# First GNN layer: the last of each group's eight source-row tiles read by one-hot matmul instead of an indirect gather

## The diff under test

For groups 4 to 403 GpSimd issues seven gathers instead of eight; the source rows of the eighth tile come from TensorE. The 12500 rows of 16 features stand in SBUF as 500 columns (4 chunks of 125 partitions) of 25 rows each, as two fp32r tables, `node_hi` and the remainder `node_lo`. An edge's source is a column and a row in it. The columns of the tile's 128 edges are loaded across 125 partitions (`col_b`), VectorE compares them with the lane numbers (`hot_c`, four chunks of 125x128), and TensorE multiplies these one-hots with the tables, eight matmuls of 400 columns into `ps_n`, in the PSUM bank of `ps_a`. VectorE masks the 25 rows with the row number (`picked`) and sums over them into the tile's place in `xg`. The bias half of that tile's row is set to zero once, and `b2` is added to its edge matrix by one more matmul of 256 columns. Column numbers are computed by GpSimd in the setup and by VectorE in the second group, and the tables are loaded and split in groups 1 and 2.

```diff
+DENSE = (0, 1, 2, 3)
...
+        self.KN, self.KP, self.KR = 4, 125, 25
...
@@ setup, gpsimd
+            for i, (g0, n) in enumerate(chunks):
+                pool.tensor_scalar(col[0:n, i, :], flt[1][i][:, T - 1::T], 1.0 / S.KR, 0.5 / S.KR - 0.5,
+                                   ALU.mult, ALU.add).then_inc(col_step, 1)
+            for move in (WHOLE, -WHOLE):
...
@@ layer0
-    ps_a = ps("ps_a", [P, W, 3, D])
+    ps_all = ps("ps_a", [P, 512])
+    ps_a = ps_all[:, 0:W * 3 * D].rearrange("p (w a o) -> p w a o", w=W, a=3)
+    ps_n = ps_all[:, W * 3 * D:W * 3 * D + KR * D]
...
+    def dense(r, lap):
+        return r in DENSE and not (isinstance(lap, int) and lap == 0)
...
@@ layer0, sync
+                    if dense(r, lap):
+                        i = DENSE.index(r) % 2
+                        need(sp, q["col_free"], count(r, lap) - 2)
+                        sp.dma_start(col_b[i][:, :], k.col_rows[bass.ds(g, 1), :].broadcast_to([KP, P])
+                                     ).then_inc(q[f"col_in{i}"], 16)
...
@@ layer0, gpsimd
-                    for t in range(T):
+                    for t in range(T - 1 if dense(r, use) else T):
@@ layer0, tensor
+                            if with_b2:
+                                last = pe.matmul(to, k.ones[0:1, :],
+                                                 k.b2_oi[0:1, :, :].rearrange("a o i -> a (o i)"),
+                                                 start=False, stop=True)
...
+                def gather_dense(g, r, n):
+                    pe.wait_ge(q["hot_c_ready"], n)
+                    pe.wait_ge(q["node_ready"], 1)
+                    need(pe, q["ps_a_free"], g - 1)
+                    for c in range(KN):
+                        for a, table in enumerate((node_hi, node_lo)):
+                            pe.matmul(ps_n, hot_c[DENSE.index(r) % 2][:, c, :],
+                                      table[:, c * KR:(c + 1) * KR, :].rearrange("p r f -> p (r f)"),
+                                      start=(c == 0 and a == 0), stop=(c == KN - 1 and a == 1),
+                                      skip_group_check=True)
...
                     if ahead or g + 2 < G:
                         turn(g + 2)
+                    todo, r1, lap1 = later(g, r, lap, 1)
+                    if todo:
+                        gather_dense(g, r1, count(r1, lap1))
                     if ahead or g >= 1:
                         scatter(g - 1, 1 - s)
@@ layer0, vector
                     for t in (2 * u, 2 * u + 1):
-                        v.wait_ge(xg_in[r][t], 16 * (lap + 1))
+                        if t == T - 1 and dense(r, lap):
+                            v.wait_ge(q["dense_x"], count(r, lap))
+                        else:
+                            v.wait_ge(xg_in[r][t], 16 * (lap + 1))
...
+                def one_hot_columns(r, lap):
+                    n, i = count(r, lap), DENSE.index(r) % 2
+                    v.wait_ge(q[f"col_in{i}"], 16 * ((lap - 1) * (ND // 2) + (DENSE.index(r) // 2 + 1)))
+                    for c in range(KN):
+                        last = v.tensor_scalar(hot_c[i][:, c, :], col_b[i][:, :], lane[0:KP, c:c + 1], None,
+                                               ALU.is_equal)
+                    last.then_inc(q["hot_c_ready"], 1)
+                    v.wait_ge(q["hot_c_ready"], n)
+                    v.sem_inc(q["col_free"], 1)
+
+                def pick_rows(g, r, n):
+                    v.wait_ge(q["scattered"], g)
+                    v.scalar_tensor_tensor(
+                        picked[:, :, :], k.iota[:, 0:KR].unsqueeze(2).broadcast_to([P, KR, D]),
+                        node_row[:, bass.ds(g + 1, 1)], ps_n.rearrange("p (r f) -> p r f", f=D),
+                        ALU.is_equal, ALU.mult).then_inc(q["picked_ready"], 1)
+                    v.wait_ge(q["picked_ready"], n)
+                    v.tensor_reduce(xg[r][:, T - 1, 0:D], picked[:, :, :].rearrange("p r f -> p f r"), X, ALU.add
+                                    ).then_inc(q["dense_x"], 1)
...
                     msg_lo(g, s)
                     if ahead or g + 3 < G:
                         edges_lo(g + 3)
+                    todo, r2, lap2 = later(g, r, lap, 2)
+                    if todo:
+                        one_hot_columns(r2, lap2)
+                    todo, r1, lap1 = later(g, r, lap, 1)
+                    if todo:
+                        pick_rows(g, r1, count(r1, lap1))
                     if ahead or g >= 1:
                         add_window(g - 1)
```

More of the change, by code:

```diff
@@ L39 @@
 HI = 2 * HR
+WHOLE = float(3 << 22)
 LN_EPS = 1e-5
@@ L136, in __init__ @@
         assert self.LC <= 512 and HI * self.LO <= n + P
+        self.KN, self.KP, self.KR = 4, 125, 25
+        assert self.KN * self.KP * self.KR == n
         self.FP = 125
@@ L161, in build @@
                   for t in range(TABLES)]
+        k.col_rows = nc.dram_tensor("col_rows", (S.G, P), f32, kind="Internal").ap()
         k.q_rows = nc.dram_tensor("q_rows", (P * S.QB, 3 * P), bf16, kind="Internal").ap()
@@ L180, in build @@
         k.b1 = sb("b1c", [P, 2], f32)
-        k.W2_io = sb("W2io", [P, 2, 256], f32)
         k.W2 = sb("W2s", [P, 2, 256], f32)
+        k.b2_oi = sb("b2_oi", [1, D, D], f32)
         k.bias = sb("biasb", [P, D], f32)
@@ L244, in setup @@
         perm = [[sb(f"perm{w}{i}", [n, T, P], i16) for i, (g0, n) in enumerate(chunks)] for w in "ds"]
+        col = sb("col", [P, CH, P], f32)
         lohi = sb("lohi", [P, CH, 2], f32)
@@ L272, in setup @@
         h_ready, stored = sem("h0_ready"), sem("rows_stored")
+        col_step = sem("col_step")
         nodes = NodesIn(nc, S, k, sem, c)
@@ L299, in _ @@
                              perm[0][i][:, :, :].rearrange("g t p -> g (t p)")).then_inc(rows_out, 16)
+            sp.wait_ge(col_step, 3 * CH)
+            for i, (g0, n) in enumerate(chunks):
+                sp.dma_start(k.col_rows[g0:g0 + n, :], col[0:n, i, :]).then_inc(rows_out, 16)
             sp.wait_ge(h_copied, 1)
@@ L307, in _ @@
             sp.wait_ge(stored, 16 * len(BOUNDS))
-            sp.wait_ge(rows_out, 32 * CH)
+            sp.wait_ge(rows_out, 48 * CH)
         @block.gpsimd
@@ L345, in _ @@
                 permute(0, i, d_perm)
+            steps = 0
+            for i, (g0, n) in enumerate(chunks):
+                pool.tensor_scalar(col[0:n, i, :], flt[1][i][:, T - 1::T], 1.0 / S.KR, 0.5 / S.KR - 0.5,
+                                   ALU.mult, ALU.add).then_inc(col_step, 1)
+            for move in (WHOLE, -WHOLE):
+                steps += CH
+                pool.wait_ge(col_step, steps)
+                for i, (g0, n) in enumerate(chunks):
+                    pool.tensor_scalar(col[0:n, i, :], col[0:n, i, :], move, None, ALU.add).then_inc(col_step, 1)
             pool.wait_ge(h_ready, 1)
@@ L457, in _ @@
             a.activation(k.W2[:, :, :].rearrange("p j (o i) -> p j o i", i=D),
-                         k.W2_io[:, :, :].rearrange("p j (i o) -> p j o i", o=D), ACT.Copy)
+                         nodes.W2_io[:, :, :].rearrange("p j (i o) -> p j o i", o=D), ACT.Copy)
+            a.activation(k.b2_oi[0:1, :, :], nodes.b2_io[0:1, :, :].rearrange("a i o -> a o i"), ACT.Copy)
         @block.tensor
@@ L494, in __init__ @@
         self.w1, self.r1, self.r2 = (sb(f"w1_{n}", [D, 256], f32) for n in ("raw", "r1", "r2"))
+        self.W2_io = sb("W2io", [P, 2, 256], f32)
+        self.b2_io = sb("b2_io", [1, D, D], f32)
         self.part = [sb(f"w1part{i}", [D, 256], bf16) for i in range(3)]
@@ L498, in __init__ @@
         self.PRE = 16 * (2 * T + 1)
-        self.ALL = 16 * (5 + 6)
+        self.ALL = 16 * (6 + 6)
     def gpsimd(self, pool):
@@ L520, in load_weights @@
         sp.dma_start(k.bias[:, :], bias.partition_broadcast(P)).then_inc(pre_in, 16)
+        sp.dma_start(self.b2_io[0:1, :, :], b2.rearrange("(a i o) -> a i o", a=1, o=D)).then_inc(packed, 16)
         for j in range(2):
@@ L523, in load_weights @@
                          b1[j * P:(j + 1) * P].rearrange("(p a) -> p a", a=1)).then_inc(packed, 16)
-        sp.dma_start(k.W2_io[:, :, :], W2.rearrange("(j p) n -> p j n", p=P)).then_inc(packed, 16)
+        sp.dma_start(self.W2_io[:, :, :], W2.rearrange("(j p) n -> p j n", p=P)).then_inc(packed, 16)
         for t, w in ((k.gamma, gamma), (k.beta, beta)):
@@ L689, in layer0 @@
     win_sum = sb("win_sum", [P, W, D], f32)
+    KN, KP, KR = S.KN, S.KP, S.KR
+    rows_in = sb("rows_in", [KP, KN, KR * 2 * D], f32)
+    node_hi, node_lo = (sb(f"node_{n}", [KP, KN * KR, D], f32r) for n in ("hi", "lo"))
+    col_b = [sb(f"col_b{i}", [KP, P], f32) for i in range(2)]
+    hot_c = [sb(f"hot_c{i}", [KP, KN, P], f32r) for i in range(2)]
+    lane = sb("lane", [P, KN], f32)
+    picked = sb("picked", [P, KR, D], f32)
+    node_col, node_row = sb("node_col", [P, G], f32), sb("node_row", [P, G], f32)
     src_i = sb("src_int", [P, G, WIDE], i32)
@@ L693, in layer0 @@
     ps_w = [ps(f"ps_w{u}", [P, 2, D, D]) for u in range(4)]
```

(80 more changed lines are left out.)

## The computation

```python
# h = relu(layernorm(x))
src, dst = edge_index
hid = relu(edge_attr @ W1 + b1)                    # E x 256
w_edge = (hid @ W2 + b2).reshape(-1, 16, 16)       # a 16x16 matrix for every edge
msgs = einsum('ei,eio->eo', h[src], w_edge)        # E x 16
aggr = segment_sum(msgs, dst, num_segments=N)
out = aggr + h @ root + bias                       # then batch norm, relu, residual
```

## The kernel as it stood

| | before |
|---|---|
| time, median of 3 | 7368.2 us |
| profiled execution: time, span of its trace | 7372.27 us, 7370.4 us |
| TensorE busy (PE) | 6811.8 us, 92% of the span |
| TensorE weight load (PEld) | 5959.8 us, 81% |
| VectorE busy (DVE) | 6428.0 us, 87% |
| ScalarE busy (ACT) | 4437.6 us, 60% |
| GpSimd busy (POOL) | 5721.3 us, 78% |
| gathers of source rows | 3232, 3085.1 us of GpSimd, 955 ns each |
| granted TensorE clock, mean | 0.989 of full speed |

### Profiler output for the unedited kernel

How to read it: one execution, slowest core, us unless ns; L and a number is a source line. 1 busy time by engine, 2 the same in 40 slices (tenths; PEclk the granted TensorE clock), 3 DMA queues, 4 the chain that set the end, 5 groups by cost and what they waited for, 6 DMA issues and landing times. The chain is left out here.

```text
span 7370.4 us, 188597 instructions
## 1 busy us (share of the span) xinstructions
PE 6811.8 (92%) x52097; PEld 5959.8 (81%) x52097; DVE 6428.0 (87%) x16833; ACT 4437.6 (60%) x8278; POOL 5721.3 (78%) x4953
## 2 busy tenths in 40 slices
PE   7888988888988998888888599999999999999997
PEld 6777777777777777777777499999999999999996
DVE  7888888888888888888888799999999999999997
ACT  4444444444444444444444478788877777778874
POOL 6777777777777777777777488888888888888886
PEclk9999999999999999999999799999999999999999
DMA  2110000100001000000001344444444555544443
GB/s 57 20 20 20 19 20 19 19 19 20 20 19 20 19 19 20 19 20 20 19 19 20 97 75 75 74 74 76 73 75 74 74 73 75 73 75 73 76 74 64
DMA packets 702593, 335.08 MB, mean 45 GB/s; under 512 B 423055, under 2 KB 646234, under 8 KB 702562
## 3 DMA queue, kind: packets, MB, share of 16 engines
q1 hardware_dynamic: 365248, 264.73, 13.9%
q0 software_dynamic: 336128, 66.50, 13.2%
q10 hardware_dynamic: 1186, 3.51, 0.1%
HBM read 301.49 MB, written 32.76 MB: 45 GB/s over the span
## 5 line engine op out<-in xcount | busy, mean ns | idle before, releaser
L728 POOL DMA_INDIRECT xg<-gather_rows,idx x3232 | 3085.1, 955 | 1006.6 <-issue 985.3
L838 PE MATMUL ps_w<-W2s,hT 128*128 128x256 f32 x12928 | 2975.2, 383 | 42.4 <-DVE prod L899 42.4
L1590 POOL DMA_INDIRECT sums<-total,row x1616 | 2540.8, 1572 | 528.6 <-issue 477.6
L838 PEld LDWEIGHTS ps_w<-W2s,hT 128*128 128x128 f32 x12928 | 2429.5, 190 | 543.6 <-DVE prod L899 182.0
L1553 PE MATMUL ps_wide<-hot_col,placed 128*128 128x392 f32 x12928 | 2435.3, 345 | 3.9 <-issue 1.8
L1553 PEld LDWEIGHTS ps_wide<-hot_col,placed 128*128 128x128 f32 x12928 | 2313.4, 196 | 6.7 <-issue 3.8
L899 DVE TENSOR_TENSOR prod<-ps_w,xg 128x512 f32<-128x512 f32 x1616 | 1079.1, 689 | 524.8 <-DMA xg<-gather_rows,idx 351.0
L1488 ACT ACTIVATE square<-iota_col,minus_col 128x784 bf16<-128x784 int16 x1212 | 1061.7, 938 | 267.8 <-PE ps_wide L1553 265.8
L767 ACT ACTIVATE hT<-ps_h,b1c 128x512 f32<-128x512 f32 x1616 | 1017.3, 680 | 325.7 <-PE ps_h L826 325.2
L1389 DVE SCALAR_TENSOR_TENSOR placed<-ps_r,src_r,halves 128x512 fp32r<-128x512 f32 x1616 | 1095.8, 737 | 0.1
L906 DVE TENSOR_REDUCE msg<-prod 128x32 f32<-128x512 f32 x1616 | 1058.3, 675 | 0.0
(11 more groups left out here) (203 smaller groups left out, 4905.4 us busy)
## 6 DMA issues: line engine op xcount, KB each, us to landing
dst_row<-dst_rows SPq DMA_DIRECT2D x404, 256.0 KB
xg<-gather_rows,idx POOLq DMA_INDIRECT x3232, 2.3
src_row<-src_rows SPq DMA_DIRECT2D x404, 128.0 KB
q_win<-q_rows SPq DMA_DIRECT2D x404, 96.0 KB
ea<-in_edge_attr SPq DMA_DIRECT2D x404, 64.0 KB
sums<-total,row POOLq DMA_INDIRECT x1616, 3.0
e<-in_edge_attr SPq DMA_DIRECT2D x404, 32.0 KB
q_rows<-Q SPq DMA_DIRECT2D x12, 768.0 KB, 5.3
```

The lines of the kernel that those rows point to most:

```text
L728: pool.indirect_dma_start(xg[r][:, t, :], None, k.rows, bass.IndirectOffsetOnAxis(ap=idx[r][:, t:t + 1], axis=0)).then_inc(xg_in[r][t], 16)
L838: last = pe.matmul(bank[:, w, :, :].rearrange("p i o -> p (i o)"), hT[half][:, j, col:col + P], k.W2[:, j, :], start=(j == 0), stop=(j == 1))
L1590: pool.indirect_dma_start(k.sums[t], bass.IndirectOffsetOnAxis(ap=row[r][:, t:t + 1], axis=0), total[r][:, t, :], None, compute_op=ALU.add ...
```

## Forecast, written ahead of the run

The prediction took VectorE's in-order chain, 10.9 us a group against GpSimd's 10.06, as the new pace: 0.85 us x 400 = 340 us more, plus a few us of setup, giving 7700 us, between 7540 and 7820.

## Measured

Change in run time: +8.9%.

The changed kernel takes 8023.6 us (median of 8 runs, 8021.2 to 8027.9) against 7368.5 us (median of 8 runs of the kernel before): 1.0889 times as long, 95% interval 1.0877 to 1.0901. The profiled execution took 8024.94 us, with a span of 8023.2 us. That is 655 us more, where 332 us more had been forecast; 8023.6 lies above the range given (7540 to 7820).

What follows compares the result with a forecast made beforehand.

Steps and rivals of the forecast that it cites:

- GpSimd sets the pace before, and its gain is at most 500 us: First layer: eight gathers of 1.258 us make 10.06 us a group; dropping one gains 500 us if nothing stood close behind.
- VectorE's chain, not TensorE's 10.4 us, becomes the pace: After the change, in-order VectorE at 10.9 us a group sets the pace, ahead of TensorE at 10.4 us.
- VectorE's old chain of 9.04 us stays as it is: VectorE's existing work per group: 9.63 us product to product, less a 0.59 us gather wait, with its own short waits.
- The added work on VectorE is 1.85 us, 10.9 us in all: Per group on VectorE: four one-hots 0.65 us, masked product and sum 1.0 together, some 0.2 of waiting between.
- The total is 400 times the difference between 10.9 and 10.06 us: Whole kernel: 0.85 us a group x 400 groups = 340 us more; setup adds a few us.
- TensorE needs 10.4 us: Per group: 8.68 us without a wait, plus eight matmuls 1.5 us and a bias matmul 0.23 us.
- The way to the other side: VectorE's new work fills only idle time and matmuls overlap better: 9.85 us a group, about 7290 us; faster 0.07.

## Afterwards

### Why the prediction was wrong

Forecast were 7700 us, between 7540 and 7820; measured were 8023.6. The main cause of the measured outcome: the change takes 1.26 us a group off GpSimd, and puts 2.52 us a group on VectorE, whose instructions run one after another and which had only about 0.8 us a group to spare. VectorE becomes the pace of the first layer. Its period is 11.65 us instead of 10.05, over 403 periods 646 us, and setup adds 8. (The 0.8 us is 10.05 less the 9.26 us a group that VectorE needed when the eighth gather was simply left out; another 0.13 us came out of its own short waits as the new work went in.)

- *GpSimd sets the pace before, and its gain is at most 500 us.* The first half is right: the eight gathers followed one another at 1.258 us, 10.06 us in all, as long as a group. But with seven gathers and nothing in place of the eighth the kernel took 7050 us, a gain of 319 us, because VectorE's chain of 9.15 us and a pause stands behind it. So the change could have won about 319 us at best, before it paid for anything.
- *VectorE's chain, not TensorE's 10.4 us, becomes the pace.* This mechanism is right, and shown. Without five of TensorE's matmuls in each group the time stayed (8028.9 us against 8023.6). Without VectorE's one-hots, 1.1 us of its chain, it fell to 7720.3 us.
- *VectorE's old chain of 9.04 us stays as it is.* Right within its short waits: 11.53 - 2.52 = 9.01 us here, and 9.15 us with the eighth gather simply left out.
- *The added work on VectorE is 1.85 us, 10.9 us in all.* This is the step that failed: the term was sized too small; it measured 2.52 us. These 0.67 us over 400 groups are 268 us, which alone take the forecast's total from 7708 to 7976 us, above the range. The four one-hots with the wait for the last of them took 1.12 us (2002.95 to 2004.07). They had been put at 0.65 plus a share of 0.2 us of waiting, as if 128 fp32 columns were quicker than 256 bf16 ones; but four of them took 0.86 us, where four of those took 0.87. Product and sum took 1.40 us (2004.07 to 2005.47), not 1.0, a price read off two products of 512. More than half of the excess is the sum (0.73 us from its start to the next instruction's, not 0.5): it reads 25 elements 64 bytes apart, and took 826 ns for 400 elements where sums of 512 neighbouring elements take 676. With its elements side by side it took 570. Why the product needs 0.67 us, and not 0.5, was not tested.
- *The total is 400 times the difference between 10.9 and 10.06 us.* A second, smaller miss, a term put at nothing: VectorE stops about 0.5 us longer than usual at the turn of its loop, once in four groups (0.6 us, 43 times in 171 groups), 0.13 us a group. Before, GpSimd's slower pace hid it; now it counts, about 51 us.
- The total mended: 0.67 us (work) and 0.13 us (pause) less 0.03 us (old chain) are 0.77 us a group or 308 us over 400 groups, and with 8 us of setup 7708 becomes 8024. The range's ends did not come from the sums: TensorE at 10.4 us a group would have given about 7504 us, not 7540, and no term stood behind 7820.
- *TensorE needs 10.4 us.* It measured 10.90 us in the kernel where it has no waits. The bias matmul took 0.62 us from its start to that of the next instruction (2012.77 to 2013.39) and not 0.23: an fp32 matmul of this program is two instructions in the trace (16 of them for the eight matmuls of a half group), which the estimate took for sixteen matmuls, and the engine's weight load stood idle 0.33 us before it. This didn't touch the time, because TensorE isn't the pace.
- *The way to the other side: the new work only fills VectorE's idle time, 9.85 us a group.* It fell. VectorE's busy time grew from 8.21 to 10.39 us a group (3186.92 and 3478.82 us of 3900), and its idle time was not filled: 0.8 us of the chain of 9.04 us before, 1.3 us of 11.65 after. Where the trace names a releaser, it is nearly always VectorE's own last result.

The Trainium skill ("SBUF — State Buffer", section "Door 1: The DMA port swizzle") says that SBUF gives its full rate to accesses that stay within a line of 16 bytes and that each step to a new line costs, so that fp32 can be strided by up to four elements for nothing. The traces agree that longer steps cost: 0.26 us more for 400 reads at 64 bytes, and 0.40 us more for 400 writes at 100 bytes; no run here tries a stride near four elements. The Trainium skill ("VectorE: DVE Perf Modes", section "The perf-mode tier table") also lists `tensor_reduce` in its slowest mode, 1x, for every type. All sums here are fp32, so no run shows the types.

### What to carry to other kernels

An engine that waits for another has less room than its idle share shows: take its chain from one mark to the same mark of the next group, leave out only waits for other engines, and keep waits for its own results and the loop's pauses. Before work is moved from the slowest engine, run the kernel with that work simply left out: it shows the most that can be won (319 us here), and any price above that loses. Look at which engine sets the pace in that run, and at what the new work costs on that engine. Price a strided sum or write by a strided row, not by a dense one of like size.

### What the runs showed of the hardware that was not expected

Turning the layout round only moved the cost: the stride that leaves the read lands on the write, and there it was dearer (about 1.0 ns an element at 100 bytes, against 0.64 ns a read at 64 bytes: (1032 - 630) / 400 and (826 - 570) / 400). The two strides differ, so no run tells writing from the longer stride.

In the kernel with five matmuls fewer, TensorE's granted clock over 150 to 4050 us was 0.94 of full speed and not 1.00:

```profile
150.00:4050.00 3900.00, 3452.27 (x21365) 2825.27 (x21365) 3481.98 (x9677) 1596.97 (x3339) 2226.23 (x2337) 0.94 0.11 21
```

After one of its longer waits a run of sixteen `ps_w` instructions took 5.17 us instead of 3.62. TensorE's granted clock was 0.50 from 2115 to 2118 us, the lower of the two levels (1.2 and 2.4 GHz), and 1.00 again from 2119 us:

```profile
2113.44 0.97 PE L935 MATMUL ps_a<-node_hi,hot_c 125*128 125x400 f32 x4 [1.98 <-DVE win_sum L1082]
...
2115.23 5.17 PE L907 MATMUL ps_w<-W2s,hT 128*128 128x256 f32 x16
```

So TensorE, freed of work, gave part of the gain back in clock: it was busy 10.33 us a group instead of 11.08, 0.75 us less, where the five matmuls had been put at 1.35. Less work alone did not do this: with VectorE's one-hots left out as well its longest wait was 1.1 us instead of 2.1, and the granted clock of the same stretch stayed at 1.00. Since TensorE wasn't the pace, the time didn't show it.
